# Steps and setup of a fused transformer layer in another order, and attention denominators held with heads on partitions

## The edit

The denominators of a tile were summed with the tokens on partitions (128 x 16), inverted there, spread to 128 x 512 by ScalarE and transposed by TensorE. After the change the 16-column head pattern is the stationary side, the sums lie as 16 x 128 with heads on partitions, VectorE clips and inverts them so, and TensorE spreads them by a product with the transposed pattern, which is made once in the setup. The four programs of a step are put in another order; the projections are split differently over a step (v in its middle, half of q in the next step). In the setup the tables are made in three instalments after the first (pairs 16 to 32, 32 to 48, 48 to 128) and not in two (16 to 32, 32 to 128), the load of w2 is issued by ScalarE behind the arrival of w_qkv, and weight preparation, first tiles and vectors' loads stand in another order. The core of the diff, by engine:

```diff
@@ GpSimd @@
             def step(s, half, rows):
                 more = rows and (not is_static(s) or s < ROW_TILES - POOL_LEAD)
-                first = is_static(s) and s == -1
+                if has(s, 2):
+                    deviation1(s + 2)
+                if is_static(s) and s == 0:
+                    coefs(4, 0, 0)
...
-                if more and not first:
+                if more:
...
                     powers(s + POOL_LEAD, 1 - half, 0)
-                if has(s, 2) and (not is_static(s) or s > -2):
-                    rstd_of(s + 2, mean1[:, 1:2], mv1, ve1, ve1_ready, rstd1, rstd1_ready)
-                    shift_of(s + 2, mean1[:, 0:1], rstd1, rstd1_ready, shift1, shift1_ready)
                 if has(s, 1):
-
...
-                if more and not first:
+                    numerator(s + 1)
+                if more:
                     powers(s + POOL_LEAD, 1 - half, 1)
                 if has(s, 0):
                     rstd(s, ve3, ve3_ready, rstd3, rstd3_ready)
                 if has(s, 1):
-                    rstd_of(s + 1, mean2[:, 1:2], mv2, ve2, ve2_ready, rstd2, rstd2_ready)
-                    shift_of(s + 1, mean2[:, 0:1], rstd2, rstd2_ready, shift2, shift2_ready)
-                if first:
-                    pool.wait_ge(tables_ready, 1)
-                    for r in range(2):
-                        powers(s + POOL_LEAD, 1 - half, r)
+                    deviation2(s + 1)
                 if more:
                     coefs(s + POOL_LEAD, 1 - half, 0)
                     coefs(s + POOL_LEAD, 1 - half, 1)
...
             pool.wait_ge(first_operands, 1)
-            for r in range(2):
-                powers(1, 1, r)
+            powers(1, 1, 0)
+            powers(1, 1, 1)
+            deviation1(0)
             pool.wait_ge(coef_ready, 1)
             coefs(1, 1, 0)
-            rstd_of(0, mean1[:, 1:2], mv1, ve1, ve1_ready, rstd1, rstd1_ready)
-            shift_of(0, mean1[:, 0:1], rstd1, rstd1_ready, shift1, shift1_ready)
             coefs(1, 1, 1)
             pool.wait_ge(second_tables, 1)
-            for r in range(2):
-                powers(2, 0, r)
+            powers(2, 0, 0)
+            powers(2, 0, 1)
             pool.wait_ge(w_abs_done, 8)
-            for r in range(2):
-                coefs(2, 0, r)
-            step(-2, 0, True)
-            step(-1, 1, True)
+            coefs(2, 0, 0)
+            deviation1(1)
+            numerator(0)
+            coefs(2, 0, 1)
+            powers(3, 1, 0)
+            deviation2(0)
+            powers(3, 1, 1)
+            coefs(3, 1, 0)
+            coefs(3, 1, 1)
+            pool.wait_ge(tables_ready, 1)
+            powers(4, 0, 0)
+            powers(4, 0, 1)
             all_steps(pool, step)
@@ ScalarE @@
-            def den_out(t):
-                act.wait_ge(dinv_ready, t + 1)
-                wait_reuse(act, spread_done, t)
-                nc.scalar.activation(den_all[:, :].rearrange("p (h d) -> p h d", h=HEADS),
-                                     den_inv.unsqueeze(2).to_broadcast([P, HEADS, D // HEADS]), ACT.Copy
-                                     ).then_inc(den_all_ready, 1)
-
...
                 if has(s, -1):
                     z3_out(s - 1, 0)
+                if has(s, 1):
+                    exps(s + 1, (1,))
+                if has(s, -1):
+                    z3_out(s - 1, 1)
+                if has(s, 2):
+                    norm1_apply(s + 2, half)
                 if has(s, 0):
                     z1_out(s)
-                if has(s, -1):
-                    z3_out(s - 1, 1)
                 if rows:
                     rows_out(s + K_LEAD)
-                if has(s, 0):
-                    gelu(s, 0)
-                if has(s, 2):
-                    norm1_apply(s + 2, half)
-                if has(s, 1) and has(s, 2):
-                    carry(s + 1)
-                if has(s, 1):
-                    den_out(s + 1)
                 if has(s, 2):
                     xT_out(s + 2)
                 if has(s, 0):
+                    gelu(s, 0)
+                if has(s, 1) and has(s, 2):
+                    carry(s + 1)
+                if has(s, 0):
                     gelu(s, 1)
+                if has(s, 0):
                     square3_of(s)
+                    z3_in(s)
                 if has(s, 2):
                     exps(s + 2, (0,))
                 if has(s, 1):
                     norm2_apply(s + 1, 1 - half)
-                if has(s, 0):
-                    z3_in(s)
-                if has(s, 2):
-                    exps(s + 2, (1,))
...
             for j in range(4):
                 w_sum(0, j)
+            act.wait_ge(wqkv_in, 16)
+            act.dma_start(w2_raw.rearrange("p (d f) -> p d f", d=DC),
+                          w2.rearrange("(d p) f -> p d f", p=P)).then_inc(w2_in, 16)
             for j in range(3):
                 w_rescale(0, j)
             rows_out(0)
             w_rescale(0, 3)
+            norm1_apply(0, 0)
+            w_evacuate(0, 0)
+            xT_out(0)
+            w_evacuate(0, 1)
             w_sum(1, 0)
-            w_evacuate(0, 0)
-            w_evacuate(0, 1)
             w_sum(1, 1)
+            exps(0, (0,))
             w_evacuate(0, 2)
             w_evacuate(0, 3)
-            norm1_apply(0, 0)
-            xT_out(0)
             w_sum(1, 2)
+            exps(0, (1,))
             w_sum(1, 3)
-            w_evacuate(0, 4)
-            w_evacuate(0, 5)
-            exps(0, (0,))
-            w_evacuate(0, 6)
-            w_evacuate(0, 7)
-            exps(0, (1,))
             rows_out(1)
-            w_rescale(1, 0)
-            nc.scalar.activation(late_squares, squares[:, :, :, 4 * TP:PAIRS], ACT.Copy).then_inc(squares_out, 1)
+            for n in range(4, 8):
+                w_evacuate(0, n)
             nc.scalar.activation(ident_half, ident[:, :], ACT.Copy).then_inc(ident_ready, 1)
-
+            act.wait_ge(heads_T, 1)
+            nc.scalar.activation(head_spread, ps_t[0:HEADS, :], ACT.Copy).then_inc(head_spread_ready, 1)
             carry(0)
-            den_out(0)
             norm1_apply(1, 1)
             xT_out(1)
-            for j in range(1, 4):
+            nc.scalar.activation(late_squares, squares[:, :, :, 6 * TP:PAIRS], ACT.Copy).then_inc(squares_out, 1)
+            for j in range(3):
                 w_rescale(1, j)
+            norm2_apply(0, 0)
+            w_rescale(1, 3)
+            act.wait_ge(tables_ready, 1)
+            w_evacuate(1, 0)
+            w_evacuate(1, 1)
+            spread_vector(b1_bc, b1, FF, bc_in)
+            exps(1, (0,))
+            w_evacuate(1, 2)
+            w_evacuate(1, 3)
+            spread_vector(gamma_bc, gamma, FF, bc_in)
             rows_out(2)
-            for n in range(4):
-                w_evacuate(1, n)
-            exps(1, (0,))
-            for n in range(4, 8):
-                w_evacuate(1, n)
-            exps(1, (1,))
-            act.wait_ge(wT_out, 16)
-            for dst, src, n, arrived in ((b1_bc, b1, FF, bc_in), (gamma_bc, gamma, FF, bc_in), (beta_bc, beta, FF, bc_in),
-                                         (b2_bc, b2, D, b2_in)):
-                act.dma_start(dst, src.rearrange("(a n) -> a n", a=1).to_broadcast([P, n])).then_inc(arrived, 16)
-            norm2_apply(0, 0)
+            w_evacuate(1, 4)
+            w_evacuate(1, 5)
+            spread_vector(beta_bc, beta, FF, bc_in)
+            w_evacuate(1, 6)
+            w_evacuate(1, 7)
+            spread_vector(b2_bc, b2, D, b2_in)
             all_steps(act, step)
@@ VectorE @@
             def invert(t):
                 dve.wait_ge(den_done, t + 1)
-                wait_reuse(dve, den_all_ready, t)
-                V.tensor_scalar(den_inv, ps_k[:, 0:HEADS], DEN_EPS, None, MAX).then_inc(den_clipped, 1)
+                wait_reuse(dve, spread_done, t)
+                if is_static(t) and t == 0:
+                    dve.wait_ge(wT_done, 8)
+                V.tensor_scalar(den_inv, ps_k[0:HEADS, 0:P], DEN_EPS, None, MAX).then_inc(den_clipped, 1)
                 dve.wait_ge(den_clipped, t + 1)
                 V.reciprocal(den_inv, den_inv).then_inc(dinv_ready, 1)
...
             def step(s, half, rows):
                 if has(s, 1):
                     key_map(s + 1)
+                    running_sum(s + 1, 1)
+                    key_value(s + 1)
                 if has(s, 2):
                     norm1(s + 2, half)
                 if has(s, 1):
+                    running_sum(s + 1, 0)
                     query_map(s + 1)
-                    key_value(s + 1)
-                    running_sum(s + 1, 1)
-                    running_sum(s + 1, 0)
                     query_sum(s + 1)
                 if has(s, 0):
                     bias1(s, 0)
+                    bias1(s, 1)
                 if has(s, 1):
                     invert(s + 1)
-                if has(s, 0):
-                    bias1(s, 1)
                 if has(s, -1):
```

(159 more changed lines are left out.)

22 lines of the change are left out of this document (11 added, 11 removed).

## The program it belongs to

```python
h = concatenate([tok(x, ...), txt], axis=1)                       # 333 tokens in each of 8 batches
h = h + attn(layernorm(h))
h = h + ffn(layernorm(h))

# attn
q, k, v = split(x @ w_qkv, 3); q, k = elu(q) + 1, elu(k) + 1
running_kv, running_ksum = decay_scan(k * v), decay_scan(k)       # s_t = decay * s_(t-1) + x_t
den = clip(sum(q * running_ksum, over the 32 values of a head), 1e-6, None)
out = (q * running_kv / den) @ w_out

# ffn
h = gelu(bitlinear(x, w1, b1)); h = layernorm(h, gamma, beta); out = bitlinear(h, w2, b2)
# bitlinear: rows rounded to 127 / max|x|, weights rounded to -1, 0, 1 times their mean
```

## The kernel as it stood

| what | value |
|---|---|
| median of 3 runs | 749.22 us (748.1 to 749.41) |
| the profiled execution | 748.35 us, its span 746.6 us |
| TensorE matmul busy | 593.7 us (80%) |
| VectorE busy | 539.1 us (72%) |
| ScalarE busy | 410.6 us (55%) |
| GpSimd busy | 339.8 us (46%) |
| TensorE busy from 80 to 100 us, granted clock | 2.42 us, 0.51 |
| TensorE busy from 140 to 160 us, granted clock | 5.30 us, 0.59 |
| TensorE busy from 390 to 418.8 us (a step that makes rows), granted clock | 27.02 us, 1.00 |
| TensorE busy from 418.8 to 449 us (the step after it), granted clock | 28.20 us, 0.94 |
| TensorE busy from 600 to 630 us (no rows made), granted clock | 28.74 us, 1.00 |

### Profiler output for the unedited kernel

How to read it: one execution, slowest core, us unless ns; L and a number is a source line. 1 busy time by engine, 2 the same in 40 slices (tenths; PEclk the granted TensorE clock), 3 DMA queues, 4 the chain that set the end, 5 groups by cost and what they waited for, 6 DMA issues and landing times.

```text
span 746.6 us, 12898 instructions
## 1 busy us (share of the span) xinstructions
PE 593.7 (80%) x4800; PEld 442.3 (59%) x4800; DVE 539.1 (72%) x791; ACT 410.6 (55%) x521; POOL 339.8 (46%) x381
## 2 busy tenths in 40 slices
PE   2148278049999899898999999999999999999553
PEld 2038257028568577585685775877786777677221
DVE  5995332928888797786887967877877887787742
ACT  1576247025566655665556556657666665766342
POOL 0088920395685765855857758521211221121100
PEclk9558679659999999999999999999999999999876
DMA  6950103200101111011011110011010001000000
GB/s 231 411 201 2 29 15 151 62 0 16 39 20 29 29 29 28 15 27 36 20 28 28 28 28 17 28 44 30 15 29 21 11 27 28 14 14 16 15 14 11
DMA packets 29538, 34.28 MB, mean 46 GB/s; under 512 B 18004, under 2 KB 19412, under 8 KB 28604
## 3 DMA queue, kind: packets, MB, share of 16 engines
q1 hardware_dynamic: 28924, 30.37, 13.5%
q10 hardware_dynamic: 576, 3.41, 1.2%
HBM read 24.07 MB, written 10.96 MB: 47 GB/s over the span
## 4 chain that ended last, share of the span: by engine, by line
PE 35%; DVE 24%; issue 13%; ACT 5%; POOL 1%; DVEq 0%; ACTq 0%; POOLq 0%
PE bank L1179 9%; PE bank_pair L1152 7%; PE bank L1138 7%; DVE arena L922 6%; PE bank_qk L1124 6%; DVE small L926 6%; PE bank_qk L1162 2%; DVE attn_work L860 2%; DVE small L882 2%; ACT arena L579 1%; DVE attn_work L854 1%; PE bank L1021 1%; ACT xT L531 1%; ACT arena L565 1%; DVE attn_work L846 1%
## 5 line engine op out<-in xcount | busy, mean ns | idle before, releaser
L1124 PEld LDWEIGHTS bank_qk<-xT,wqkv_sb 128*128 128x128 f32 x1344 | 157.2, 194 | 19.5 <-issue 10.2
L1124 PE MATMUL bank_qk<-xT,wqkv_sb 128*128 128x128 f32 x1344 | 161.5, 279 | 5.4 <-ACT xT L531 5.3
L904 DVE SCALAR_TENSOR_TENSOR arena<-bank_pair,small,arena 128x1024 f32<-128x1024 f32 x42 | 53.8, 1281 | 68.0 <-PE bank_pair L1152 68.0
L1138 PE MATMUL bank<-w2T,arena 128*128 128x512 bf16 x336 | 88.6, 400 | 7.0 <-ACT arena L565 7.0
L426 POOL TENSOR_TENSOR small<-small 128x1 f32<-128x1 f32 x63 | 35.0, 555 | 125.8 <-DVE small L917 122.5
L1152 PE MATMUL bank_pair<-w1T,arena 128*128 128x512 bf16 x336 | 90.0, 416 | 1.5 <-ACT arena L572 0.8
L597 ACT ACTIVATE arena<-arena 128x1024 f32<-128x1024 f32 x42 | 44.2, 1053 | 74.6 <-DVE arena L904 74.6
L1179 PE MATMUL bank<-wout_sb,arena 128*128 128x512 f32 x168 | 78.1, 609 | 2.2 <-DVE arena L874 2.2
L1124 PE MATMUL bank<-xT,wqkv_sb 128*128 128x128 f32 x672 | 78.6, 275 | 0.0
L1124 PEld LDWEIGHTS bank<-xT,wqkv_sb 128*128 128x128 f32 x672 | 76.7, 192 | 0.1
L387 POOL TENSOR_TENSOR kprod<-tab 128x512 f32 (+1 forms) x30 | 43.4, 1445 | 70.8 <-DVE tab L766 35.4
(11 more groups left out here) (159 smaller groups left out, 1109.0 us busy)
## 6 DMA issues: line engine op xcount, KB each, us to landing
arena<-in_L_ffn_w_dram SPq DMA_DIRECT2D x2, 4096.0 KB, 22.0
h_sb<-token_rows SPq DMA_DIRECT2D x21, 256.0 KB
out_dram<-arena SPq DMA_DIRECT2D x20, 256.0 KB
token_rows<-kst SPq DMA_DIRECT2D x16, 256.0 KB, 2.6
wqkv_sb<-in_L_attn_w_qkv_dram SPq DMA_DIRECT2D x1, 3072.0 KB, 24.7
token_rows<-in_txt_dram SPq DMA_DIRECT2D x1, 1232.0 KB
w1T<-in_x_dram SPq DMA_DIRECT2D x1, 1024.0 KB, 5.5
wout_sb<-in_L_attn_w_out_dram SPq DMA_DIRECT2D x1, 1024.0 KB, 19.1
```

The lines of the kernel that those rows point to most:

```text
L904: V.scalar_tensor_tensor(g_ff[:, part], pair[:, :], r1, b1_bc[:, part], MULT, ADD).then_inc(gpre_ready, 1)
L1124: ins = nc.tensor.matmul(bank[:, f * P:(f + 1) * P], wqkv_sb[:, k, w0 + f * P:w0 + (f + 1) * P], xT[:, k, :], start=(k == 0), stop=(k == D ...
L1138: ins = nc.tensor.matmul(ps_o[:, :], yqT[:, f, :], w2T[:, f, :], start=(f == 0), stop=(f == FC - 1))
```

## Expected

Before, TensorE nearly bounds the step; after, a loop closed once per step was to set its length. 749 us, less 37 in the setup, plus 18 x 3.7 in the steps and 3 in the tail, gave about 781 us, range 758 to 806.

## Measured

The kernel now needs 15.3% more time.

The kernel after the change takes 863.1 us (median of 4 runs, 861.83 to 864.29) against 748.79 us before (748.1 to 749.41): ratio 1.1527, 95% interval 1.1506 to 1.1547. The profiled execution has a span of 861.5 us, 114.9 us more than before.

A forecast was written before the change was run, and what follows sets the result against it.

The forecast's parts named there:

- two links: ScalarE's step: second normalisation only after scaling, 1.28 us table load, about 1.1 us key exponentials; first normalisation before quantised tile's eviction.
- the length of the loop: Closed loop once per step: about 31 us without rows being made, 32.5 us with them, against 28.0 us before.
- VectorE's wait in front of the quantisation: In each step VectorE idles some 4 us before its quantisation, now last in its step; TensorE about as long.
- could add more: In the steps: low TensorE clock in the new gaps might lengthen the time further; no size given.
- VectorE's first affine pass: End of setup: estimated at 137 us instead of 174.2, 37 us gained.
- The waits named: Setup: ScalarE's 12.28 us for tile 1's deviation and VectorE's 18.42 us for normalised tile 0, both orders mended.
- that whole wait: Setup: GpSimd's powers no longer precede tile 2's deviation, which before was applied only at 164.41 us.
- The tail: End of the kernel, after the steps: 3 us added.
- the new denominators would decide nothing: In the steps: head-summing product about as long as before; dropping ScalarE's spread saves nothing on the loop.
- The strongest way to the other side: Exponentials and scaling overlap VectorE's other work, steps stay at 28 us, setup alone decides: about 712 us; faster 0.14.

## Afterwards

### Why the prediction was wrong in size and right in cause

**The main cause.** The forecast was 781 us (758 to 806); the kernel took 863.1 us. It became 114 us slower because the new order of the steps of VectorE, ScalarE and TensorE closes a loop that is passed once per step and is longer than TensorE's work: quantisation, keys and statistics (VectorE), inverse deviation (GpSimd), normalisation and eviction (ScalarE), the feed-forward's first product (TensorE), and from there over gelu, affine pass and scaling back to the next quantisation. With only these three orders put back, the new setup and the new denominators kept, the kernel took 715.3 us instead of 863.1, and the mean step 26.95 us instead of 34.94.

**The loop, as forecast.** The forecast named two links in ScalarE's program: the second normalisation behind scaling, table load and key exponentials, and the eviction of the quantised tile behind the first normalisation of the tile two further. Both are in the trace. With the first link's order swapped alone the kernel was 17.9 us faster (845.2 us), with the second's 44.5 us (818.6 us), with both 72.4 us (790.7 us). The rest, 4.0 us a step down to the three old orders, lies in the same rearrangement of the three programs; it was not split further. What is seen of it with both swaps in: TensorE stands 2.56 us before transposing the first normalised tile, and VectorE up to 2.2 us before the quantisation that is now last in its step.

**The step that failed: the length of the loop.** The forecast summed it to 31 us without rows being made and 32.5 with them, a loss of 3.7 us a step; measured were 34.2 us (mean of the last 6 steps, 583.62 to 788.93 us) and 35.3 (mean of the first 12, 160.09 to 583.62), a loss of 6.9 us a step in the mean. The forecast's own two lengths, weighted with 6 and 12 steps, give a loss of 4.0 us a step and 787 us; that is not the miss. Durations had been taken from a step in which the operations stood in other company. VectorE's wait in front of the quantisation was as forecast, 3.84 us and about 4; TensorE's was 5.96 and not about 4.

Three terms were too short. The first product, 1.89 us for eight in the step that was summed, took 3.59, because TensorE had stood for 6 us and its granted clock was 0.50; the forecast saw that gap coming and left its price out of the sum as "could add more". Filling the gap with useless products made the kernel 35 us faster (827.8 us), so the low clock was 2.0 us a step. GpSimd's deviation of a normalisation (add, power, shift), 1.25 us in that step before the change (414.12 to 415.37 us), took 2.66 for the first one (459.98 to 462.64 us), because it now runs beside VectorE's second scan: the 128x1 addition took 1.11 us, and 0.19 us for the second normalisation in the same step (L413 at 450.10 us), where VectorE was idle; the shift took 0.75 us and not 0.26, beside another product of VectorE. The third is small: VectorE's longer inverse (0.94 us) and a residual now stand between the last bias and the centring, whose first operation began about 0.5 us after gelu had ended (439.47 to 439.94 us). In the step from 456.36 to 491.59 us the three add up to 3.6 us, where 2.7 were missed (35.2 against 32.5 us). The forecast did not list its terms, so which others were too long, by 0.9 us together, stays open.

The Trainium skill, "SBUF — State Buffer", section "SBUF: two separate sides", says that VectorE and GpSimd share a pair of ports which one instruction, of VectorE's for example one with two SBUF inputs against a GpSimd instruction that reads SBUF, holds whole while the other engine blocks. The trace agrees: the addition of 1.11 us began 0.17 us after the scan (128x544 with two inputs, 1.29 us) and ended, at 461.09 us, with it (459.81 + 1.29 = 461.10).

**The setup gained less.** Forecast was that VectorE's first affine pass, from which the steps are counted, would start at 137 us, 37 us earlier; it came at 160.1, 14 us earlier. The waits named did go: tile 2 was normalised at 140.9 us, not at 164.4. The forecast counted that whole wait as gained, and two things were missed. VectorE's second instalment of the tables, placed ahead of the division, took 10.3 us beside GpSimd (87.66 to 97.96 us), and TensorE stood 7.6 us for the division. And part of GpSimd's work for the later rows was moved, not saved: it had stood ahead of tile 2's deviation, and now stands behind it, ahead of the inverse deviation that the affine pass needs. GpSimd first stood 10.27 us for tile 2's statistics, then worked almost without a break, and the affine pass waited 3.24 us for it. GpSimd's rows after the change:

```profile
138.28 1.11 POOL L413 TENSOR_TENSOR small<-small 128x1 f32<-128x1 f32 x1 [10.27 <-DVE small L845]
...
159.51 0.55 POOL L424 TENSOR_TENSOR small<-small 128x1 f32<-128x1 f32 x1
```

So the affine pass followed the normalisation of tile 2 by 19.2 us, where it had been 9.8. With the old steps of the other three engines in the new setup, GpSimd's new order kept, it also was 18.0 us (143.09 to 161.12), and there VectorE's division waited for GpSimd:

```profile
152.98 0.69 DVE L891 TENSOR_TENSOR arena<-attn_work,bank_qk 128x512 f32<-128x512 f32 x1 [5.28 <-POOL attn_work L430]
```

This is read from the two traces; no run put GpSimd's order alone back, so its share of the missing 23 us is not shown.

**The tail and the denominators.** The tail, what follows the affine pass of step 18, was forecast to lose 3 us and lost 4.2. That the new denominators would decide nothing was right: put alone into the kernel before, they took 746.8 us, a gain of 0.2% (interval 0.9965 to 0.9991). The forecast's arithmetic was sound in form: setup, 18 steps and tail, -14 + 125 + 4, give the measured 115 us, where it had -37 + 67 + 3.

**The strongest way to the other side** had been steps that stay at 28 us and a setup that alone decides, 712 us. It did not happen: the steps grew. That the kernel with the three old orders put back came near this figure, at 715.3 us, is chance: its steps took 26.95 us and not 28, and its setup gained less than 37 us. The new setup brought the first affine pass from 177.2 us (denominators alone) to 161.1 us. The other half of its gain over the kernel with the denominators alone (746.8 us), 0.8 us a step, goes with the setup and GpSimd's new order; which of its moves gives it was not tried.

### What to carry to other kernels

When programs of several engines are reordered, follow each engine's new order round once, from one step to the next, and add up the closed loop that it makes; a wait put ahead of an independent operation in an in-order program joins two chains that had been parallel. Price the terms of such a sum as they will run: at the clock that the gap before them leaves, and beside whatever will then be running on the other engines. A change of many parts is worth taking apart: here the setup, the denominators and GpSimd's order were together a gain of 4.5%, hidden under the rest, and the whole was a loss of 15%.

### What the runs showed of the hardware that was not expected

- Work of no use can pay: 20 products of 128 x 512 in a 6 us gap, 4.49 us of them per step, took the next eight products from 3.59 to 1.90 us and the kernel from 863.1 to 827.8 us. The Trainium skill, "TensorE: Matmul & The Clock Gate", section "HAM oscillation — how this bites in real kernels", describes a kernel in which each wait for data lets the clock fall to half and the next products start cold. The trace agrees (granted clock 0.50 from 428.2 to 431.5 us and from 464.2 to 467.7 us, each behind a gap of 6 us).
- A wait that moves takes the low clock with it: with the eviction alone swapped, the first product ran at full speed, and transposes and head sums behind the moved gap of 3.43 us took 2.9 us, at a granted clock of 0.53. Over the 18 steps they took 2.5 us in the mean so, and 1.9 with both swaps, where the gap was 2.56 us in the step shown. This difference, 0.65 us a step or 12 us, is about what the two swaps gave more together (72 us) than one by one (62 us); no run tested that it is the reason.
- A switch of ScalarE's function table cost the 1.28 us of its row and next to nothing more: scaling ended at 450.71 us, the first exponential began at 452.02. The Trainium skill, "ScalarE: Activation LUTs", section "What ACT_TABLE_LOAD costs", gives 1283 ns for the load and about 1380 ns more for a drain. The first agrees; the second is not in this trace.
- VectorE's inverse of the same 2048 values took 0.94 us as 16 x 128 and 0.25 us as 128 x 16, and 0.16 us as 128 x 1 for 128 values (the last two in the kernel before): in these three it went by the elements per partition, not by the number of values.
